# Layer-0 sliding attention: banded score tiles and turned scores in place of turned probabilities

**Profiler page.** One profiled execution on the slowest core, in us unless ns is written; L12 is line 12 of the kernel. 1 busy time (PEld: TensorE's weight loads), 2 busy tenths in 40 slices (PEclk: granted clock), 3 DMA queues, 4 the chain that ended last, 5 costly groups with the idle time before them and its releaser, 6 DMA issues. The chain is left out here.

```text
span 2449.7 us, 65475 instructions
## 1 busy us (share of the span) xinstructions
PE 2073.8 (85%) x25517; PEld 1488.0 (61%) x25518; DVE 1540.6 (63%) x4382; ACT 977.1 (40%) x2122; POOL 570.6 (23%) x1125
## 2 busy tenths in 40 slices
PE   2877887777789999986859999999888884999967
PEld 1555554555478888874646777777677773545435
DVE  1888888888746666672375666666545553666626
ACT  1444444444434444431103444434244551444422
POOL 1112121112111222221140111111122224555512
PEclk9999999999999999997889999999899995999989
DMA  6000000000010000002240000000000000000000
GB/s 232 1 0 0 0 0 0 0 0 0 1 44 2 7 7 5 5 6 59 76 124 1 0 0 0 0 0 0 1 1 0 0 1 1 1 0 0 0 1 34
DMA packets 30681, 37.41 MB, mean 15 GB/s; under 512 B 9195, under 2 KB 22164, under 8 KB 30088
## 3 DMA queue, kind: packets, MB, share of 16 engines
q1 hardware_dynamic: 28552, 32.28, 3.9%
q0 software_dynamic: 2048, 4.00, 0.6%
HBM read 27.03 MB, written 9.44 MB: 15 GB/s over the span
## 5 line engine op out<-in xcount | busy, mean ns | idle before, releaser
L500 ACT ACTIVATE a_probs<-a_scores,a_nmax 128x128 f32<-128x128 f32 x512 | 146.1, 370 | 226.4 <-DVE a_nmax L597 224.1
L1088 DVE RECIPROCAL x_rden<-x_den 128x256 f32<-128x256 f32 x64 | 112.2, 1753 | 62.9 <-ACT x_den L1035 60.6
L1729 DVE RECIPROCAL t_rden<-t_den 128x256 f32<-128x256 f32 x64 | 112.0, 1749 | 54.0 <-ACT t_den L1691 54.0
L336 PE MATMUL a_scores<-a_kT,a_qT 128*128 128x512 f32 x256 | 131.8, 596 | 0.0
L1530 POOL TENSOR_TENSOR t_rstd<-t_mv,g_consts 128x1 f32<-128x1 f32 x32 | 33.5, 1048 | 399.5 <-DVE t_mv L1744 399.5
L2197 DVE TENSOR_REDUCE f_q_pad<-f_rows_ps 128x16 f32<-128x2048 f32 x32 | 73.4, 2293 | 75.9 <-PE f_rows_ps L1979 75.9
L1900 POOL TENSOR_TENSOR f_gain<-f_gain,g_consts 128x20 f32<-128x20 f32 x32 | 114.1, 3567 | 2.5
L2103 ACT ACTIVATE f_probs<-f_cols_ps 128x1024 f32<-128x1024 f32 x64 | 62.0, 1021 | 82.4 <-PE f_cols_ps L1997 82.4
L597 DVE TENSOR_REDUCE a_nmax<-a_scores 128x4 f32<-128x512 f32 x128 | 87.5, 684 | 3.1 <-PE a_scores L336 1.5
L2103 ACT ACTIVATE x_probs<-x_cols_ps 77x1024 f32<-77x1024 f32 x64 | 61.8, 1014 | 53.4 <-PE x_cols_ps L2002 53.4
L592 DVE COPY a_kT<-a_in_ps 32x256 f32<-32x256 f32 x128 | 53.8, 420 | 44.6 <-PE a_pick_ps L325 43.3
(11 more groups left out here) (431 smaller groups left out, 5677.6 us busy)
## 6 DMA issues: line engine op xcount, KB each, us to landing
g_m_w<-in_m_w SPq DMA_DIRECT2D x2, 2048.0 KB, 18.0
expert_slots<-x_zero SPq DMA_DIRECT2D x8, 320.0 KB
m_tok<-expert_slots SPq DMA_DIRECT2D x8, 320.0 KB, 3.1
expert_results<-m_res SPq DMA_DIRECT2D x8, 320.0 KB, 2.4
g_x<-in_x SPq DMA_DIRECT2D x4, 512.0 KB, 5.6
m_fc_mix<-in_f_fc_mix SPq DMA_DIRECT2D x8, 256.0 KB
m_pj_mix<-in_f_pj_mix SPq DMA_DIRECT2D x8, 256.0 KB
m_pj_s<-in_f_pj_s SPq DMA_DIRECT2D x8, 256.0 KB
```

The source lines that it names most:

```text
L336: pe.matmul(scores[g % 2][:], qT[:, g, :], kT[:, g], start=False, stop=True, skip_group_check=True).then_inc(scored[g], 1)
L500: last = act.activation(probs[:, g, j, :], scores[g % 2][:, j, :], ACT.Exp, bias=nmax[:, g, j:j + 1])
L1088: dve.reciprocal(rden[:, PAIR * u:PAIR * (u + 1), :], den[:, PAIR * u:PAIR * (u + 1), :]).then_inc(inverted[u], 1)
L1729: dve.reciprocal(rden[:, PAIR * h:PAIR * (h + 1), :], den[:, PAIR * h:PAIR * (h + 1), :]).then_inc(inverted[h], 1)
```

**Timings so far.**

| | before |
|---|---|
| median of three runs | 2451.22 us |
| profiled execution, its own time | 2451.47 us |
| span of its trace | 2449.7 us |
| mean granted TensorE clock | 0.959 |
| busy over the span: PE, DVE, ACT, POOL | 2073.8, 1540.6, 977.1, 570.6 us |
| score products of this block, both records (L336) | 131.8 us, mean 596 ns |
| turns of the probabilities (L342) | 80.4 us |
| exponentials of this block (L500) | 146.1 us |

**Reference program.**

```python
q = _rope(x @ Wq, HD); k = _rope(x @ Wk, HD); v = x @ Wv          # HD = 8, H = 16
...                                # out_comp, out_sel: compressed and selected blocks
sw = jnp.einsum('bhsd,bhtd->bhst', q4, k4) * SCALE
wmask = (cols <= rows) & (cols > rows - WIN)                      # WIN = 32
a_win = _masked_softmax(sw, wmask[None, None])
out_win = jnp.einsum('bhst,bhtd->bhsd', a_win, v4).transpose(0, 2, 1, 3).reshape(b, s, DOUT)
g = jax.nn.softmax(x @ Wg + bg, axis=-1)
out = g[..., 0:1] * out_comp + g[..., 1:2] * out_sel + g[..., 2:3] * out_win
return out @ Wo + bo
...
x = _layernorm(x + _L0_attn_ref(x, ...), axis=-1)                 # followed by five more blocks
```

**Change tried.** The four score groups become one pass over a four-bank PSUM tile, `wide_ps`. Row maxima come from banded tiles: 32 query rows against the 64 keys that their windows can reach, 64 small products per batch. The negated maximum is written into a ninth channel of the padded queries (the keys have a one there), the queries are turned a second time, and the scores are computed again, turned (keys on partitions), with the shift inside the product. The exponential then runs in two halves of 1024 columns and yields probabilities already turned, so their transposes and copies go. The mix runs in two parts, one behind each half, and writes into the same PSUM tile; its copy out must end before the next batch's scores. The turn of the small probabilities and that of the output stand behind the mix. The key copies become one on ACT; the norm of `x` moves one turn later.

```diff
-        scores = [ps(f"scores{n}", [P, GROUP, P]) for n in range(2)]
-        pT_ps, oT_ps = ps("pT_ps", [P, GROUP, P]), ps("oT_ps", [P, GROUPS, P])
...
+        wide_ps = ps("wide_ps", [P, GROUP, 512])
...
             def turn_k(b):
-                pe.wait_ge(s.qT_ready, b + 1)
                 pe.wait_ge(s.picked, b)
                 for g in range(GROUPS):
-                    bank = in_ps if g < GROUPS // 2 else pick_ps
-                    mm = pe.transpose(bank[:, (g % 2) * P:(g % 2 + 1) * P], chunk(qk_pad[:, 1], g), G.ident[:])
+                    mm = pe.transpose(pick_ps[:, g * P:(g + 1) * P], chunk(qk_pad[:, 1], g), G.ident[:])
                 mm.then_inc(s.kT_ps, 1)
 
-            def score(b, g):
+            def score(b):
 
                 pe.wait_ge(s.qT_ready, b + 1)
-                pe.wait_ge(s.k_half, b + 1)
                 pe.wait_ge(s.kT_ready, b + 1)
-                pe.wait_ge(exped[(g + 2) % GROUPS], b + 1 if g >= 2 else b)
-                pe.matmul(scores[g % 2][:], G.ident_bf[:], spread(G.window_mask[:], 1, GROUP), start=True, stop=False,
-                          skip_group_check=True)
-                pe.matmul(scores[g % 2][:], qT[:, g, :], kT[:, g], start=False, stop=True, skip_group_check=True).then_inc(scored[g], 1)
-
-            def turn_p(b, g):
-                pe.wait_ge(exped[g], b + 1)
-                pe.wait_ge(s.pT_ready, GROUPS * b + g)
-                for j in range(GROUP):
-                    mm = pe.transpose(pT_ps[:, j, :], probs[:, g, j, :], G.ident[:])
-                mm.then_inc(s.pT_ps, 1)
-
-            def pv(b, g):
-                pe.wait_ge(s.pT_ready, GROUPS * b + g + 1)
+                pe.wait_ge(s.oT_out, b)
+                for n in range(GROUP):
+                    pe.matmul(wide_ps[:, n, 0:GROUPS * 2 * WINDOW].rearrange("p (g k) -> p g k", g=GROUPS), G.ident_bf[:],
+                              spread(G.band_mask[:, 0:2 * WINDOW], 1, GROUPS), start=True, stop=False, skip_group_check=True)
+                for g in range(GROUPS):
+                    for turn in range(GROUP):
+                        for n in range(GROUP):
+                            i = (n + turn) % GROUP
+                            mm = pe.matmul(wide_ps[lane(i), n, g * 2 * WINDOW:(g + 1) * 2 * WINDOW], qT[lane(n, HD), g, lane(i)],
+                                           kT[lane(n, HD), g, i * WINDOW:(i + 2) * WINDOW], start=False, stop=True, skip_group_check=True)
+                mm.then_inc(s.scored, 1)
+
+            def turn_shifted(b):
+
+                pe.wait_ge(s.maxed, b + 1)
+                for g in range(GROUPS):
+                    mm = pe.transpose(in_ps[:, g * P:(g + 1) * P], chunk(qk_pad[:, 0], g), G.ident[:])
+                mm.then_inc(s.q2_ps, 1)
+
+            def score_turned(b):
+
+                for n in range(GROUP):
+                    pe.matmul(wide_ps[:, n, :], G.window_mask[:], spread(G.ident_bf[:], 1, GROUPS), start=True, stop=False,
+                              skip_group_check=True)
+                pe.wait_ge(s.q2_ready, b + 1)
+                for g in range(GROUPS):
+                    for n in range(GROUP):
+                        mm = pe.matmul(wide_ps[:, n, g * P:(g + 1) * P], kT[lane(n), g, WINDOW:], q2T[lane(n), g, :],
+                                       start=False, stop=True, skip_group_check=True)
+                mm.then_inc(s.scoredT, 1)
+
+            def mix(b):
                 pe.wait_ge(s.v_ready, b + 1)
-                pe.wait_ge(s.oT_out, b)
-                for j in range(GROUP):
-                    mm = pe.matmul(oT_ps[j * SLOT:(j + 1) * SLOT, g, :], v_aug[:, g * GROUP + j, :], pT[:, g % 2, j, :],
-                                   start=True, stop=True, skip_group_check=True)
-                mm.then_inc(s.pv_done, 1)
+                for half in range(2):
+                    pe.wait_ge(s.exped, 2 * b + half + 1)
+                    for g in range(GROUPS):
+                        for n in (2 * half, 2 * half + 1):
+                            mm = pe.matmul(wide_ps[lane(n), 0, g * P:(g + 1) * P], v_aug[:, g * GROUP + n, :], probs[:, n, g, :],
+                                           start=True, stop=True, skip_group_check=True)
+                mm.then_inc(s.mixed, 1)
...
             def body(b, first, last):
-                score(b, 0)
+                score(b)
                 importance(b)
                 if not first:
-                    pv(b - 1, 2)
-                    turn_p(b - 1, 3)
+                    turn_back(b - 1)
+                turn_shifted(b)
+                score_turned(b)
                 if not last:
                     turn_x(b + 1)
-                score(b, 1)
-                if not first:
-                    pv(b - 1, 3)
                 pick(b)
                 if not last:
                     project(b + 1)
-                turn_p(b, 0)
-                score(b, 2)
-                if not first:
-                    turn_back(b - 1)
-                pv(b, 0)
-                turn_p(b, 1)
+                mix(b)
                 if not first:
                     turn_small(b - 1)
-                score(b, 3)
-                score_small(b)
+                if not first:
+                    turn_o(b - 1)
                 if not last:
                     turn_q(b + 1)
-                if not first:
-                    turn_o(b - 1)
-                pv(b, 1)
-                if not last:
                     turn_k(b + 1)
+                score_small(b)
                 if not first:
                     out_project(b - 1)
-                turn_p(b, 2)
                 if not last:
                     compress(b + 1)
 
             over_batch(pe, NB, body)
...
             def qT_out(b):
                 act.wait_ge(s.qT_ps, b + 1)
-                act.wait_ge(s.small_ps, b)
                 act.copy(qT[:].rearrange("p g t -> p (g t)"), in_ps[:]).then_inc(s.qT_ready, 1)
 
-            def k_half(b):
-
+            def kT_out(b):
                 act.wait_ge(s.kT_ps, b + 1)
-                for j in range(GROUP):
-                    rows = slice(j * SLOT, (j + 1) * SLOT)
-                    last = act.copy(kT[rows, GROUPS // 2:, j, :], pick_ps[rows, 0:2 * P].rearrange("p (g t) -> p g t", t=P))
-                last.then_inc(s.kT_ready, 1)
+                act.copy(kT[:, :, WINDOW:], pick_ps[:].rearrange("p (g t) -> p g t", t=P)).then_inc(s.kT_ready, 1)
+
+            def q2_out(b):
+                act.wait_ge(s.q2_ps, b + 1)
+                act.copy(q2T[:].rearrange("p g t -> p (g t)"), in_ps[:]).then_inc(s.q2_ready, 1)
 
...
-            def exps(b, g):
-                act.wait_ge(maxed[g], b + 1)
-                for j in range(GROUP):
-                    last = act.activation(probs[:, g, j, :], scores[g % 2][:, j, :], ACT.Exp, bias=nmax[:, g, j:j + 1])
-                last.then_inc(exped[g], 1)
-
-            def pT_out(b, g):
-                act.wait_ge(s.pT_ps, GROUPS * b + g + 1)
-                act.copy(pT[:, g % 2], pT_ps[:]).then_inc(s.pT_ready, 1)
+            def exps(b, half):
+                act.wait_ge(s.scoredT, b + 1)
+                banks = slice(half * GROUP // 2, (half + 1) * GROUP // 2)
+                act.activation(probs[:, banks].rearrange("p n g t -> p n (g t)"), wide_ps[:, banks], ACT.Exp).then_inc(s.exped, 1)
 
             def oT_out(b):
-                act.wait_ge(s.pv_done, GROUP * (b + 1))
-                act.copy(oTp[:], oT_ps[:]).then_inc(s.oT_out, 1)
+                act.wait_ge(s.mixed, b + 1)
+                act.copy(oTp[:].rearrange("p g t -> p (g t)"), wide_ps[:, 0, :]).then_inc(s.oT_out, 1)
...
             def body(b, first, last):
+                q2_out(b)
                 exps(b, 0)
-                if not first:
-                    pT_out(b - 1, 3)
                 if not last:
                     xT_out(b + 1)
+                exps(b, 1)
                 if not first:
-                    oT_out(b - 1)
-                    small_exp(b - 1)
-                exps(b, 1)
-                exps(b, 2)
+                    smallT_out(b - 1)
+                oT_out(b)
                 if not last:
                     new_values(b + 1)
                     gate_exp(b + 1)
                 if not first:
-                    smallT_out(b - 1)
+                    o_out(b - 1)
                 if not last:
                     qT_out(b + 1)
-                exps(b, 3)
-                if not first:
-                    o_out(b - 1)
-                if not last:
-                    k_half(b + 1)
+                    kT_out(b + 1)
+                small_exp(b)
 
...
-            def kT_out(b):
-
-                dve.wait_ge(s.kT_ps, b + 1)
-                for j in range(GROUP):
-                    rows = slice(j * SLOT, (j + 1) * SLOT)
-                    last = dve.tensor_copy(kT[rows, 0:GROUPS // 2, j, :], in_ps[rows, 0:2 * P].rearrange("p (g t) -> p g t", t=P))
-                last.then_inc(s.k_half, 1)
-
```

(166 more changed lines are left out.)

**Estimate beforehand.** One chain through the single PSUM tile was taken to bound the kernel: about 12 us through the mix plus 6.2 behind it, summed as 18.3, taken as 18.4 per batch against 19.1; 22 us gained, 2429 us, range 2385 to 2470.

**After the run.** Run time went down by 2.5%.

The changed kernel takes 2390.26 us (median of four runs, 2383.73 to 2395.77), the one before 2450.4 us in the same comparison: a ratio of 0.9747 (95% interval 0.9711 to 0.9783). Forecast were 2429 us in a range of 2385 to 2470. The range held the time, but the gain is 60 us and not 22.

A forecast was written before the change was run, and what follows sets the result against it.

The forecast's parts named there:

- That DVE would stop being the fullest engine, one chain would set the pace, and the maximum over half the columns would take about 1.2 us: Layer 0 loop: DVE falls from 16.0 to about 11 us per batch; the single PSUM tile makes one chain.
- The small products at 30 ns a record, 3.8 us: PE's score pass: 64 small products as 128 records, estimated at 3.8 us per batch, 4.3 with masks.
- Nothing between the scores and the maximum: Chain on the PSUM tile: 4.3 us of products with masks, then directly 1.3 for the maximum, no wait listed.
- Full clock, a fallen clock only as the way to be slower: TensorE clock in the loop: gaps in the chain lowering it appear only in the slower case, chance 0.22.
- slower case: Tiny products at 45 ns instead of 30, or lowered clock: 1.9 us more per batch, 2490 us at full size; chance 0.22.
- The work behind the mix at 6.2 us: PE from mix to next score: turns, small scores, output projection, compression, two waits on ACT; 6.2 us per batch.
- Only the loop was counted: Layer 0's batches: 32 times 0.7 is 22 us gained; the other layers keep their instructions and time.

**Why the direction was right and the size wrong.**

The main cause of the measured gain is the narrow maximum on a chain that runs through one PSUM tile. With the score tiles made full width again, and all else of the change kept, the kernel took 2442.8 us against 2390.3: banding is worth 52 of the 60 us. Nearly all of it is DVE's single maximum, 1.21 us instead of 2.27: with the narrow one taken twice and PE's work left alone the kernel took 2441.0 us. Against the kernel before on the same chip these two stand at 0.996 and 0.995, the changed kernel at 0.975. Without banding the kernel is 9 us faster than the one before. That understates the turned scores: in the traces the first block ends 21.5 us earlier with them alone, and 72.1 us with banding too; part of either is lost again in later blocks whose code is the same. But the exponentials, transposes and copies that they save are largely paid back in waiting along the chain: without banding DVE's work fell from 16.0 to 13.0 us a turn, and the turn only from 19.06 to 18.62. What banding would give in the kernel before, where four maxima stand in four groups, was not run.

The forecast added up one turn of the loop and took 18.4 us against 19.1 before, a gain of 22 us. Its terms sum to 18.0; it wrote 18.3 and added a tenth for handoffs, so 0.4 us of the 18.4 belong to no term. The turn measured 17.06 us on the average, 17.09 in the one from 304.90 to 321.99 us of the trace:

| leg of the turn | forecast | measured |
|---|---|---|
| band masks and 64 small products | 4.3 | 2.01 |
| DVE not yet free for the maximum | 0 | 1.32 |
| maximum | 1.3 | 1.26 |
| second turning of the queries, copy | 1.3 | 1.90 |
| rest of masks, turned products | 1.3 | 1.96 |
| exponentials with a copy between | 2.4 | 2.18 |
| mix | 1.2 | 1.51 |
| PE's work from the mix to the next scores | 6.2 | 4.95 |
| sum | 18.0 | 17.09 |

- *That DVE would stop being the fullest engine, one chain would set the pace, and the maximum over half the columns would take about 1.2 us:* right. The maximum took 1.21 us. DVE went from 16.0 to 12.0 us a turn, and 1.13 us more on the chain cost 1.6: the length, and in every second turn 0.8 us at the lower clock.
- *The small products at 30 ns a record, 3.8 us:* wrong. All 128 took 1.47 us, 11.5 ns each. The price came from products of another shape, 128 or 77 columns wide and 1.03 or 1.11 us for 32 records, which by themselves make 32 to 35 ns and not 30. The small ones are 32 columns wide and go to 16 different places in the array. That the width and the places make the difference is argued from these groups, not tested by itself. The Trainium skill ("TensorE: Matmul & The Clock Gate", Part 3, section "The mechanism") says that tiles at different places overlap, starting about 4 ns apart; the trace agrees that they overlap, at 11.5 ns for a load and a product of 8 rows by 64 columns. At the forecast price the products would have ended 2.3 us later, and the maximum, 0.27 us behind them as in a run with the products issued twice, would have started 1.25 us later: by that estimate 40 us in 32 turns, about all of the 38 us by which the gain exceeded the forecast. Issuing them twice, 1.62 us more of PE's time, made a turn 0.68 us longer and the kernel 2414.6 us.
- *Nothing between the scores and the maximum:* wrong, the step that was left out. DVE, coming from the small scores and the residual, was still at the compressed scores, and the maximum started 1.32 us late; that ate more than half of what the products saved. With the maximum put ahead of the compressed scores, no work changed, the kernel took 2367.0 us.
- *Full clock, a fallen clock only as the way to be slower:* wrong. The granted clock of the loop is 0.90, with the turning of the queries at 1.06 us instead of 0.66 and the masks behind it at 1.69 instead of 1.03. So the kernel was faster in spite of it. In the kernel with the maximum first, turns with and without the dip differ by about 1.0 us (16.7 against 15.7 us); with dense products added ahead of the scores they differ by 1.6 us (17.9 against 16.3). The forecast's price of its slower case, 1.9 us a turn, was above both.
- *The work behind the mix at 6.2 us:* wrong by 1.25 us. Up to the end of the mix the forecast summed to 11.8 us and measured 12.14, but that is luck: products 2.3 us too dear against a wait left out and two legs 1.3 us longer, part of them at the lower clock. What remains of the miss of 1.3 us is this term, and the 0.4 us that no term held. Behind the mix the forecast added durations of neighbouring PE groups that in fact overlap. PE's rows of that leg, timeline of after:

```profile
302.01 0.66 PE L326 MATMUL a_in_ps<-g_consts,a_qk_pad 128*128 128x128 f32 x4
...
302.50 0.60 PE L332 MATMUL a_pick_ps<-g_consts,a_qk_pad 128*128 128x128 f32 x4
...
302.94 0.38 PE L427 MATMUL a_small_ps<-a_sel_mask,g_ident_bf 128*128 128x512 bf16 x1
...
303.15 1.05 PE L429 MATMUL a_small_ps<-a_ks_bd,a_q2T 128*128 128x128 f32 x8
...
304.05 0.39 PE L400 MATMUL a_tail_ps<-g_a_wo,a_oT 128*128 128x128 f32 x2
...
304.36 0.39 PE L406 MATMUL a_pick_ps<-a_qk_pad,g_a_comp 128*8 128x128 f32 x2
...
304.58 0.38 PE L406 MATMUL a_pick_ps<-a_qk_pad,g_consts 128*8 128x128 f32 x2
```

Their durations sum to 3.85 us; from the first start to the next scores (304.90) pass 2.89. The starts give the pace; the durations of neighbouring groups overlap, here by a quarter of their sum.

- *Only the loop was counted:* from the last projection to the next block's first copy it is 36.7 us after against 45.3 before (607.9 - 571.2 and 680.0 - 634.7). This stretch holds the last turn as well as the run-out behind it. Its 8.6 us, the loop's 62 us and a first projection 1.6 us earlier make the 72 us by which the block ends earlier; 16 us are lost again in later blocks of this trace. The forecast had the other layers keep their time.
- The split of the mix into two parts, one behind each half of the exponential, gives nothing: with one wait for both halves the kernel took 2387.9 us, the same within the intervals.

Open stays what exactly lets the clock fall. Filling PE's idle 1.45 us with more small products left the loop at 0.89 and no turn with its masks at the full clock; eight dense products in the same place brought 0.96 and 16 of 32 turns. Thin products seem not to hold the clock as dense ones do. That is what the two runs suggest; the wait for the maximum, 0.42 us in both, may have its part, and why the dense products help in only half of the turns is not known.

**What to carry to other kernels.**

Where one buffer makes a chain through three engines, price the chain by start times and not by durations, and ask of each engine on it what it is still doing when its step comes due: here 1.3 us of small DVE jobs ahead of the maximum cost 23 us, and the split of the mix brought none. A narrower reduction on such a chain paid more than its own length: with 1.13 us more on the chain the loop's granted clock fell too, from 0.90 to 0.87. Many small tiles that land in different parts of the array took about as long as the few wide products that they replace (the score pass with its masks 2.01 us against 2.13), so their worth lay in the maximum behind them; and they were not seen to hold TensorE's clock.

**What the hardware showed that was not expected.**

- 128 load-and-product pairs of 8x32 by 8x64 in 1.47 us, 11.5 ns a pair, where 16 wide-output products of 8x77 took 1.03 us in 32 records, 32 ns each. The Trainium skill ("TensorE: Matmul & The Clock Gate", the section "Wait — 56ns, not 53.3ns?") states that starts never come closer than about 25 ns, however few columns move. Spread over 16 tiles they do, by this trace, and the measurement decides.
- Turns of the same instructions come in two lengths: 15.6 to 15.9 or 16.6 to 16.9 us in the loop of the kernel with the maximum first, 16.3 to 16.7 or 17.5 to 17.9 in the one with dense products, according to whether the masks of the turned scores run in 1.03 or in 1.7 to 1.9 us. Either kernel has 16 turns of each kind.
- A block whose code is the same took different times in traces of different kernels. Layer 1's cross attention, from its first copy to its last, took 235.2 us before, 243.2 after, and 232.6 in the changed kernel with one wait ahead of the mix. With one trace of each kernel it is open whether what stands ahead of the block decides this or the single execution. The views of that copy, of before and of after:

```profile
L1868 POOL COPY x_xs<-g_x x32: 283/286/293, 1767.0 to 2002.2; 128x128 f32 x26, 128x128 f32<-128x128 f32 x6
```
```profile
L1844 POOL COPY x_xs<-g_x x32: 283/288/295, 1702.1 to 1945.3; 128x128 f32 x26, 128x128 f32<-128x128 f32 x6
```

In a stretch of each that holds it, the granted clock was 0.96 before and 0.92 after. A block's own gain is therefore best read at its end, and the whole kernel's from medians.
